# Attention and routed FFN on one core: an output projection, a copy and a transpose take other places in the odd step

## What was changed

In steady steps, three things change place. The copy of the projected values out of `bank_b` (ScalarE) goes from the odd step, behind its first exponential, to slot 7 of the even step, ahead of the last exponential. The output projection goes from behind the value burst of the odd step to slot 1, behind the second head's transposed scores; VectorE adds it to the residual in slot 2 instead of 3. The transpose of the maxima goes behind the value burst in odd steps; in even steps it stays ahead of it. From step 62 on the output projection had its new place already.

```diff
+                    if k == 7 and at.r % 2 == 0 and at.has(2):
+
+                        wait(act, s_vp, at.pairs(2, add=1))
+                        wait(act, s_PV, at.pairs(2, 4, -4))
+                        nc.scalar.activation(
+                            V[at.odd_pair(2)][:].rearrange("p s b h e -> p (s b h) e")[:, :, 0:D],
+                            bank_b[:].rearrange("p (g e) -> p g e", e=D)[:, 0:32, :], ACT.Copy).then_inc(s_Ve, 1)
                     if at.has(0):
...
-                    if k == 0 and at.r % 2 == 1 and at.has(1):
-
-                        wait(act, s_vp, at.pairs(1, add=1))
-                        wait(act, s_PV, at.pairs(1, 4, -4))
-                        nc.scalar.activation(
-                            V[at.odd_pair(1)][:].rearrange("p s b h e -> p (s b h) e")[:, :, 0:D],
-                            bank_b[:].rearrange("p (g e) -> p g e", e=D)[:, 0:32, :], ACT.Copy).then_inc(s_Ve, 1)
...
-                    if k == (3 if at.r < WIDE else 2) and at.r % 2 == 1 and at.has(-3):
+                    if k == 2 and at.r % 2 == 1 and at.has(-3):
...
+            def turn_maxima(at, *readers_before):
+
+                wait(pe, s_msp, at.value(1, 2))
+                bank = bank_of_maxima(at.r)
+                held(at, bank, *readers_before)
+                nc.tensor.transpose(bank[:].bitcast(BF16)[0:4 * H, 0:P],
+                                    Mb[:, at.mod(2, 1)].rearrange("p a h -> p (a h)"),
+                                    ident_b[:]).then_inc(s_TM, 1)
+
             def output(at):
...
-                held(at, bank_b, (s_OT, at.pairs(-3, add=1), NP), (s_tme, at.value(1, 2), NB))
+                held(at, bank_b, (s_OT, at.pairs(-3, add=1), NP), (s_Ve, at.pairs(1, add=1), NP))
...
-                    if at.r >= WIDE and not even and k == 1 and at.has(-3):
+                    if not even and k == 1 and at.has(-3):
                         output(at)
...
-                    if k == 2 and at.has(1):
-
-                        wait(pe, s_msp, at.value(1, 2))
-                        bank = bank_of_maxima(at.r)
-                        held(at, bank, (s_Ve, at.pairs(0 if even else 1, add=1), NP), (s_xte, at.pairs(-6 if even else -7, add=1), NP))
-                        nc.tensor.transpose(bank[:].bitcast(BF16)[0:4 * H, 0:P],
-                                            Mb[:, at.mod(2, 1)].rearrange("p a h -> p (a h)"),
-                                            ident_b[:]).then_inc(s_TM, 1)
+                    if k == 2 and at.has(1) and even:
+                        turn_maxima(at, (s_Ve, at.pairs(0, add=1), NP), (s_xte, at.pairs(-6, add=1), NP))
                     if k == 2 and at.has(-1):
                         values(at, 1)
+                    if k == 2 and at.has(1) and not even:
+                        turn_maxima(at, (s_Ve, at.pairs(1, add=1), NP), (s_x2, at.pairs(-3, add=1), NP))
...
-                    if at.r < WIDE and not even and k == 2 and at.has(-3):
-                        output(at)
```

## The computation

```python
q = split_heads(_proj(x, Wq, bq)); k = split_heads(_proj(c, Wk, bk)); v = split_heads(_proj(c, Wv, bv))
q = _apply_rotary(q_emb, q); k = _apply_rotary(k_emb, k)
scores = jnp.einsum('bhtc,bhsc->bhts', q, k) / math.sqrt(K_CH)
p_attn = jax.nn.softmax(scores, axis=-1)
out = jnp.einsum('bhts,bhsc->bhtc', p_attn, v)
return _proj(out.transpose(0, 1, 3, 2).reshape(b, N_HEADS * K_CH, t_t), Wo, bo)   # added to x
```

## Where the time went without the edit

| | us |
|---|---|
| median of 3 runs | 729.23 (728.94 to 733.04) |
| profiled execution, its own time | 728.83 |
| its span in the trace | 726.9 |
| TensorE busy | 675.4 (93%) |
| VectorE busy | 577.7 (79%) |
| ScalarE busy | 492.0 (68%) |
| GpSimd busy | 484.0 (67%) |

### One profiled run, no edit

One profiled execution on the slowest core, in us unless ns is written; L12 is line 12 of the kernel. 1 busy time (PEld: TensorE's weight loads), 2 busy tenths in 40 slices (PEclk: granted clock), 3 DMA queues, 4 the chain that ended last, 5 costly groups with the idle time before them and its releaser, 6 DMA issues.

```text
span 726.9 us, 18614 instructions
## 1 busy us (share of the span) xinstructions
PE 675.4 (93%) x5775; PEld 450.9 (62%) x5775; DVE 577.7 (79%) x1329; ACT 492.0 (68%) x1115; POOL 484.0 (67%) x851
## 2 busy tenths in 40 slices
PE   2589999999999999999999999999999999999994
PEld 1355555555655555565555555556568888888883
DVE  6579999888989988988988998889857534466666
ACT  3257888878888878878878888877752355555551
POOL 3665877766877877887877887885365035665653
PEclk9989999999999999999999999999999999999999
DMA  5655644445465564454454454455138745778775
GB/s 159 186 141 172 194 132 130 126 138 155 124 188 153 153 187 140 147 162 145 126 158 139 141 168 144 126 151 155 51 103 254 199 119 165 221 250 285 247 233 168
DMA packets 97398, 118.80 MB, mean 163 GB/s; under 512 B 13076, under 2 KB 81559, under 8 KB 97304
## 3 DMA queue, kind: packets, MB, share of 16 engines
q1 hardware_dynamic: 89940, 100.19, 46.7%
q0 software_dynamic: 6864, 16.93, 6.5%
q10 hardware_dynamic: 500, 0.49, 0.3%
HBM read 76.90 MB, written 42.11 MB: 164 GB/s over the span
## 4 chain that ended last, share of the span: by engine, by line
PE 78%; issue 7%; ACT 5%; DVE 2%; POOL 1%; SPq 1%; DMA 1%; ACTq 0%; DVEq 0%; POOLq 0%
PE bank_o L1449 16%; PE bank_st L1534 15%; PE banks_s L1466 10%; PE bank_st L1654 10%; PE bank_b L1515 5%; ACT Pr L880 5%; PE banks_s L1672 5%; PE bank_st L1423 4%; PE bank_b L1478 3%; PE bank_b L1587 2%; PE banks_s L1430 2%; PE bank_b L1554 2%; PE bank_b L1597 1%; PE bank_b L1642 1%; PE banks_s L1642 1%
## 5 line engine op out<-in xcount | busy, mean ns | idle before, releaser
L880 ACT ACTIVATE Pr<-bank_st 128x512 f32<-128x512 f32 x503 | 288.8, 596 | 73.9 <-PE bank_st L1534 68.6
L1211 DVE TENSOR_REDUCE M<-banks_s 128x4 f32<-128x1024 f32 x256 | 306.3, 1216 | 37.9 <-PE banks_s L1466 36.6
L1534 PE MATMUL bank_st<-QK 98*128 98x256 bf16 x1006 | 195.3, 275 | 7.1 <-ACT Pr L880 0.2
L1466 PE MATMUL banks_s<-QK 72*128 72x256 bf16 x1024 | 187.9, 276 | 8.5 <-DMA QK<-parts 7.2
L1534 PEld LDWEIGHTS bank_st<-QK 98*128 98x128 bf16 x1006 | 79.2, 98 | 97.2 <-ACT Pr L880 68.9
L1449 PE MATMUL bank_o<-Pr,wide 128*32 128x256 f32 x2048 | 138.3, 386 | 0.5 <-ACT Pr L880 0.5
L816 POOL DMA_INDIRECT results<-Pr,ids_out x79 | 78.5, 994 | 78.6 <-issue 43.0
L1466 PEld LDWEIGHTS banks_s<-QK 72*128 72x128 bf16 x1024 | 99.8, 98 | 24.7 <-issue 6.1
L784 POOL TENSOR_TENSOR work<-turned,tab 128x256 f32<-128x256 f32 x62 | 47.3, 764 | 80.3 <-ACT turned L846 80.2
L846 ACT ACTIVATE turned<-bank_b,bias_qk 64x256 f32<-64x256 f32 x126 | 59.0, 469 | 36.4 <-PE bank_b L1515 28.5
L1654 PE MATMUL bank_st<-QK,xn 128*128 x316 | 82.0, 382 | 0.4 <-issue 0.4
(11 more groups left out here) (189 smaller groups left out, 987.4 us busy)
## 6 DMA issues: line engine op xcount, KB each, us to landing
QK<-parts SPq DMA_DIRECT2D x127, 288.0 KB
parts<-parts_sb SPq DMA_DIRECT2D x64, 192.0 KB, 2.4
wide<-slots SPq DMA_DIRECT2D x79, 130.0 KB, 2.5
ctx_kv<-ctx_dram SPq DMA_DIRECT2D x64, 128.0 KB, 2.3
xT_all<-results SPq DMA_DIRECT2D x14, 512.0 KB, 4.7
QK<-w_gu SPq DMA_DIRECT2D x8, 512.0 KB, 4.6
parts<-parts_sb SPq DMA_DIRECT2D x31, 128.0 KB, 2.8
X<-x_dram SPq DMA_DIRECT2D x7, 512.0 KB, 5.4
```

The source lines that it names most:

```text
L880: nc.scalar.activation(Pr[k][:], bank_of_scores(at.r, k)[:], ACT.Exp, scale=SCALE).then_inc(s_exp, 1)
L1211: nc.vector.tensor_reduce(M[:, c].rearrange("p (g o a) -> p g o a", o=2, a=2)[:, k % 4 - 1:k % 4 + 1, k // 4, :], banks_s[:, half:half + 1 ...
L1466: last = nc.tensor.matmul(banks_s[:, bank + T * t:bank + T * t + T], Q[c][0:KR, ORDER[k], P * t:P * t + P], K[c][0:KR, ORDER[k], :], start ...
L1534: last = nc.tensor.matmul(bank_of_scores(at.r, k)[:, T * s:T * s + T], K[c][0:MROW + 2, ORDER[k], P * s:P * s + P], Q[c][0:MROW + 2, ORDER ...
```

## A guess before measuring

The prediction took TensorE and ScalarE to bound the kernel in turns where the change acts. About 0.1 us late in some 30 odd steps made 3 us, giving 732 us, 8 times in 10 between 720 and 740 us.

## On the chip

Change in run time: +0.6%.

The changed kernel takes 734.23 us (median of 12 runs, 731.85 to 737.20) against 729.77 us before (12 runs): the ratio is 1.006 with a 95% interval of 1.0042 to 1.0079. It is slower by 3 to 6 us. The profiled execution took 735.09 us (span 733.2 us, before 726.9).

What follows compares the result with a forecast made beforehand.

Steps and rivals of the forecast that it cites:

- The gain and the loss: Odd step: the projection (about 0.5 us) leaves ScalarE's 1.29 us gap; the copy delays the even step's last exponential.
- The copy and its wait: Ahead of the even step's last exponential: some 0.2 us of new idle time plus 0.27 us of copy.
- The delay of TensorE: Odd step: second scores at 409.3 instead of 408.76, third about 410.25 instead of 409.39; fourth exponential 0.4 us late.
- What stays at the end of the odd step: The turned projection comes at about 413.2, 0.1 us late; some 30 odd steps make 3 us.
- The slower way: The fourth exponential's whole 0.4 us stays in each odd step: 12 us, 741 us; slower by over 1% given 0.23.
- The faster way: If the copy's wait is hidden, the projection's 0.5 us leaves each gap: 714 us; faster by over 1% given 0.2.

## Afterwards

### Why the prediction was right, and where its terms were off

The forecast was 732 us, within 1% of the kernel before, and 734.23 us was measured: 0.6% slower. The gain and the loss nearly cancel, as forecast; one term at the end of the sum was too small.

- **The main cause.** The copy of the projected values, placed ahead of the last exponential of the even step, makes the kernel slower. With that move alone the kernel took 736.37 us against 729.27; with all of the change but the copy behind that exponential it took 722.95 us, 11.3 us less than the changed kernel's 734.23.
- **The copy and its wait.** ScalarE copies the values behind its normalising copy and ahead of the last exponential of the even step, while TensorE is still projecting them. The prediction put 0.2 us of idle time and 0.27 us of copy ahead of that exponential. The trace shows 0.53 us: 1.04 us between the normalising copy and the exponential instead of 0.51. With the values projected ahead of the last scores, so that the copy waits for nothing, the time was 729.68 us: that order is worth 4 to 5 of the 11 us. How the rest divides isn't shown, as the last scores themselves came 0.54 us later in that kernel. The Trainium skill, page "PSUM — Partial Sum Buffer", section "Engine vs sequencer instructions", calls ScalarE's queue strictly first in, first out. The trace agrees: the scores of that exponential were listed from 409.40 with 0.39 us, done by 409.79, and it started at 410.68, behind the copy that came at 410.40.
- **The delay of TensorE.** The prediction had the second scores of the odd step 0.54 us late, the third ones 0.86 us and the fourth exponential 0.4 us: measured from the last scores of the even step they are 0.54, 0.95 and 0.44 us late. These steps were right.
- **What stays at the end of the odd step.** The prediction left 0.1 us at ScalarE's read of the next projection (`turned`), 3 us in all. The trace shows 0.26 us there in the pair that was read and 0.16 us a pair over 27 pairs; the medians are 4.5 us apart. This term was mis-sized: the next projection starts when the maxima's copy is out, as said, but the copy ends at 414.45 and the projection's matmul starts at 414.65, 0.2 us behind it. The prediction's times (the copy out at 412.45, the read at 413.2), with the 0.70 us that lie between that matmul and the read in the kernel before (412.37 to 413.07), leave 0.05 us. The place of the transpose, which makes that wait, matters little by itself: with the transpose back ahead of the burst the read was only 0.07 us late, but a later transpose through the same bank waited 0.33 us instead of 0.18, a pair took 15.68 us instead of 15.71, and the kernel 732.75 us.
- **The slower way.** The prediction's way to a slower result was that 0.4 us of each odd step stays, 12 us. In the change 0.16 us stayed; with the copy's move alone it was 0.23 us a pair, and the kernel took 7.1 us more than before: TensorE's wait ahead of the third scores shrank from 0.31 to 0.16 us and took up a part.
- **The faster way.** The prediction's way to a faster result was that the output projection's 0.5 us comes off each gap of ScalarE if the copy's wait is hidden, 714 us. With the copy behind the last exponential of the even step, out of its way, the early projection and the transpose behind the burst brought a pair from 15.54 to 15.39 us, 0.15 us and not 0.5: 722.95 us. In that kernel ScalarE still waits 0.48 us ahead of the third exponential and 0.69 us for the maxima. The gap of 1.29 us ahead of the fourth exponential was divided, not closed. The changed kernel shows the same over the whole run: ScalarE's idle time ahead of the exponentials fell by 29.9 us, and that ahead of the maxima's copy rose by 22.6 us.
- **Busy time would have said nothing.** TensorE was busy 675.4 us in the kernel before, 679.6 in the changed one, 675.3 in the kernel of 722.95 us, and 675.1 in one of 744.85 us (the change with the copy left in its old place). The Trainium skill, page "Trainium Kernel Development and Optimization", section "Performance Expectations", says that matmul busy time tells badly how near a kernel is to its limit, since matmuls are pipelined. These four numbers agree, in that they don't follow the kernels' times.

### What to carry to other kernels

When an instruction is moved ahead on an in-order engine, look at what then stands behind it and who waits for that: here a copy of 0.28 us went in front of the exponential that frees a bank for TensorE, and with the copy one place later the kernel took 11 us less. Look also at whether its own input is ready at the new place; with its producer ordered earlier the kernel took 4 to 5 us less. And moves that depend on each other must be judged together: the early projection with the copy in its old place cost 15 us, with the copy behind the last exponential of the even step it won 7.

### What the runs showed that was not expected

- The early output projection with the values' copy in its old place was the slowest kernel of all (744.85 us). A wait of 0.78 us put into TensorE's order between the second and the third scores cost 0.53 us a pair, though ScalarE's gap behind it was over 1 us in the kernel before.
- What a place of the copy costs depends on the projection's. From behind the odd step's first exponential to behind the even step's last one, the move changed nothing with the projection late (729.43 and 730.55 us) and took 21.9 us off with it early (744.85 and 722.95). From ahead of that last exponential to behind it, it took off 0.25 us a pair with the projection late (736.37 and 730.55 us) and 0.32 with it early (734.23 and 722.95).
- Listed durations overlap on ScalarE: the copy is listed with 0.38 us and the next instruction starts 0.28 us behind its start, an exponential with 0.60 and a neighbour starts 0.51 us behind. The spacing of starts is what a sum needs.
